# Self-attention among a tile's rows: scores computed twice, the second time transposed with the maximum subtracted

## The edit

Queries and keys are stored twice, by parity of the head: a strip of 32 features holds two heads of 16, and in each copy the other head's features of the keys are zero. The zeroed rows have one row with a one in the keys (the marker). Scores of a step are computed per strip, a matmul over 32 rows and one head's columns; VectorE writes the negated maxima, TensorE transposes them, and VectorE adds them to the queries, where they come to lie on the marker's row. The next step computes the scores again with keys and queries exchanged, so that the result is transposed and has its maximum subtracted, interleaved with the first scores of its own half tile. One exponent instruction covers the 8 heads and writes what the last matmul takes as stationary operand. The values have one more column of ones, whose products are the sums. The mask is added in both score passes. The projections of later groups move into the steps, and each is evacuated twice, once per parity.

The core of the diff (added lines of the shared class and of the loop in two of the stages):

```diff
...
+    STRIP, HD, JS = 32, 16, 4
...
+        self.q, self.keys = (s.sb(f"{name}_by_parity", [P, DC, 2, B * T]) for name in ("queries", "keys"))
+        self.q_max = s.ring("queries_and_max", 2, [P, 2, n])
+        self.top, self.pT = s.ring("neg_max", 2, [P, 2 * P]), s.ring("probsT", 3, [P, 8, n])
+        self.values = s.ring("values_and_one", 3, [P, value_heads, self.HD + 1])
+        self.out, self.inverse = s.ring("heads_out", 3, [P, D]), s.ring("inverse_sums", 2, [P, 8])
+        self.parity, self.scaled_parity, self.marker = (s.sb(name, [P, 2]) for name in (
+            "head_parity", "scaled_parity", "max_row"))
...
+    def scores_of(self, slot, n):
+        return slot[0:n].rearrange("p b (a x) -> p (b a) x", a=2)[:, :, 0:2 * n]
+    def tensor_scores(self, step, cols, wait_inputs, between=None):
+        pe, two = self.k.nc.tensor, self.two
+        parts = []
+        if self.halves(step):
+            n, c = self.width_of(step // 2), step % 2
+            slot = two.claim(pe, ("scores", step))
+            wait_inputs(step // 2)
+            parts.append((slot, n, 0, lambda rows, e, c=c, cs=cols(step // 2): (self.q[rows, c, e, cs],
+                                                                               self.keys[rows, c, e, cs])))
+        if self.halves(step - 1):
+            n, c = self.width_of((step - 1) // 2), (step - 1) % 2
+            slot = two.claim(pe, ("scoresT", step - 1))
+            pe.wait_ge(*self.one.emptied(("max", step - 1)))
+            parts.append((slot, n, 1, lambda rows, e, c=c, n=n, cs=cols((step - 1) // 2): (
+                self.keys[rows, c, e, cs], self.q_max[(step - 1) % 2][rows, e, 0:n])))
+        if not parts:
+            return
+        last = {}
+        for first in range(2):
             if self.mask is not None:
...
+                for slot, n, turned, _ in parts:
+                    fixed, moving = (self.hidden, self.idents) if turned else (self.idents, self.hidden)
+                    for b in range(2):
+                        pe.matmul(self.scores_of(slot.t, n)[:, 2 * b + (first ^ turned), :], fixed[0:n, 0, 0:n],
+                                  moving[0:n, 0:2, 0:n], start=True, stop=False)
+            if first:
+                if between is not None:
+                    between()
+                pe.wait_ge(*self.strips_done.now())
+            for e in range(2):
+                for b in range(2):
+                    for slot, n, turned, operands in parts:
+                        j = 2 * b + (first ^ turned)
+                        fixed, moving = operands(slice(j * self.STRIP, (j + 1) * self.STRIP), e)
+                        last[turned] = pe.matmul(self.scores_of(slot.t, n)[:, j, e * n:(e + 1) * n], fixed, moving,
+                                                 start=self.mask is None, stop=self.mask is None or e == 1)
+            if not first:
+                last[parts[-1][2]].then_inc(self.strips_done.tick(), 1)
+        for slot, _, turned, _ in parts:
+            last[turned].then_inc(slot.full, 1)
+    def tensor_max(self, step):
+        pe, n = self.k.nc.tensor, self.width_of(step // 2)
+        bank = self.one.claim(pe, ("max", step))
+        pe.wait_ge(*self.two.emptied(("scores", step)))
+        for e in range(2):
+            ins = pe.transpose(bank.t[:, e * n:(e + 1) * n], self.top[step % 2][0:n, e * P:(e + 1) * P],
+                               self.k.ident[0:n, 0:n])
         ins.then_inc(bank.full, 1)
...
+            ins = pe.matmul(bank.t[0:n, h * w:(h + 1) * w], self.pT[step % 3][0:n, h, 0:n],
+                            self.values[i % 3][0:n, value_of(8 * half + h), :], start=True, stop=True)
...
+        act.activation(self.pT[step % 3][0:n, :, 0:n].rearrange("p (j e) t -> p j e t", e=2),
+                       self.scores_of(self.two.tile(("scoresT", step)), n).rearrange("p j (e t) -> p j e t", e=2),
+                       ACT.Exp).then_inc(self.two.free(("scoresT", step)), 1)
...
+        dve.tensor_reduce(self.top[step % 2][0:n, self.HD:2 * P - self.HD].rearrange("p (e x) -> p x e", e=2)
+                          [:, 0::self.STRIP, :],
+                          self.scores_of(self.two.tile(("scores", step)), n).rearrange("p j (e s) -> p j e s", e=2),
+                          AX.X, ALU.max, negate=True).then_inc(self.two.free(("scores", step)), 1)
+    def vector_queries(self, step, cols):
+        dve, n, key = self.k.nc.vector, self.width_of(step // 2), ("max", step)
+        dve.wait_ge(*self.one.full(key))
+        if step >= 2:
+            dve.wait_ge(*self.two.full(("scoresT", step - 2)))
+        dve.tensor_tensor(self.q_max[step % 2][:, :, 0:n],
+                          self.one.tile(key)[:, 0:2 * n].rearrange("p (e t) -> p e t", e=2),
+                          self.q[:, step % 2, :, cols(step // 2)], ALU.add).then_inc(self.one.free(key), 1)
...
+        dve.reciprocal(inverse, heads[:, :, self.HD:]).then_inc(self.inverse_done.tick(), 1)
...
+                          heads[:, :, 0:self.HD], inverse.broadcast_to([n, 8, self.HD]), ALU.mult
+                          ).then_inc(self.one.free(key), 1)
...
+            for n in range(2 * B + 3):
+                att.tensor_scores(n, cols, wait_inputs)
+                if att.halves(n - 2):
+                    att.tensor_out(n - 2, lambda h: h)
+                if att.halves(n) and n % 2 == 0:
+                    values(n // 2)
+                if att.halves(n):
+                    att.tensor_max(n)
+                prepare(n, project)
+                if last_of(n) >= 0:
+                    k.nxt.tensor(last_of(n), one)
...
+                    for e in range(2):
+                        act.activation(att.q[:, m, e, gc], one.tile(key)[:, 0:GC], ACT.Copy,
+                                       scale=att.scaled_parity[:, e:e + 1]).then_inc(one.free(key), 1)
...
+                    for e in range(2):
+                        dve.tensor_scalar(keys[:, m, e, gc], one.tile(key)[:, 0:GC], att.parity[:, e:e + 1],
+                                          att.marker[:, e:e + 1], ALU.mult, ALU.add).then_inc(one.free(key), 1)
...
+                if att.halves(n) or att.halves(n - 1):
+                    att.tensor_scores(n, cols, wait_inputs, lambda: heads(n))
+                else:
+                    heads(n)
+                if at(n, 0) >= 0:
+                    values(at(n, 0))
+                if att.halves(n):
+                    att.tensor_max(n)
+                if at(n, 4) >= 0:
+                    transposes(at(n, 4))
+                if at(n, 5) >= 0:
+                    out(at(n, 5))
+                prepare(n, project)
+                if at(n, 6) >= 0:
+                    k.nxt.tensor(at(n, 6), one)
...
```

More of the change, by code:

```diff
@@ L1073, in vector_mask, with vector_tables @@
+    def vector_tables(self):
         k, dve, n = self.k, self.k.nc.vector, self.n
[L1074 to L1087, removed]
+        for tile in self.top:
+            dve.memset(tile[:], 0.0).then_inc(self.cleared.tick(), 1)
+        for tile in self.values:
+            dve.memset(tile[:, :, self.HD:], 1.0).then_inc(self.cleared.tick(), 1)
+        dve.wait_ge(*self.head_mask_loaded.at(1))
+        dve.tensor_reduce(self.parity[:], self.head_mask[:].rearrange("p (a e) -> p e a", e=2), AX.X, ALU.add
+                          ).then_inc(self.tables_set.tick(), 1)
+        for e in range(2):
+            dve.tensor_reduce(self.marker[:, e:e + 1], k.ident[:, self.HD * (1 - e)::self.STRIP], AX.X, ALU.add
+                              ).then_inc(self.tables_set.tick(), 1)
+        dve.wait_ge(*self.tables_set.at(1))
+        dve.tensor_scalar(self.scaled_parity[:], self.parity[:], 0.25, None, ALU.mult
+                          ).then_inc(self.tables_set.tick(), 1)
+        dve.wait_ge(*self.tables_set.at(4))
+        if self.mask is not None:
+            dve.wait_ge(*self.table_loaded.at(1))
+            for tile, src in ((self.hidden, self.table), (self.idents, k.ident)):
+                dve.tensor_copy(tile[0:n], src[0:n, 0:n].unsqueeze(1).broadcast_to([n, 4, n])
+                                ).then_inc(self.mask_set.tick(), 1)
@@ L1088, in tensor_scores @@
             if self.mask is not None:
-                if step == 0 and q == 0:
+                if step == 0:
                     pe.wait_ge(*self.mask_set.at(2))
-                ins = pe.matmul(out, self.ident[0:n, 0:n], self.mask_table[0:n, :, 0:n], start=False, stop=True)
-        ins.then_inc(bank.full, 1)
[L1094 to L1103, removed]
+                for slot, n, turned, _ in parts:
[3 more added lines that the diff above has]
+                                  moving[0:n, 0:2, 0:n], start=True, stop=False)
@@ L1118, in scalar_exp @@
         act, n = self.k.nc.scalar, self.width_of(step // 2)
-        sm, p = self.small[step % 5], self.probs[step % 3]
-        S = self.two.tile(("scores", step))[0:n, :, 0:4 * n].rearrange("p q (h s) -> p q h s", h=4)
```

(189 more changed lines are left out.)

439 lines of the change are left out of this document (178 added, 261 removed).

## The program it belongs to

```python
# latent attention (c_kv projected to keys and values); the block with experts has the same softmax
attn = jnp.where(causal, jnp.einsum('bhqd,bhkd->bhqk', q, k) / sqrt(16), -jnp.inf)
attn = jax.nn.softmax(attn, axis=-1)
out = jnp.einsum('bhqk,bhkd->bhqd', attn, v)
# relative attention: one more summand, no mask
scores = (content + rel) / sqrt(16)
```

## The kernel as it stood

| | us |
|---|---|
| median of 3 runs (4053.99 to 4060.82) | 4055.15 |
| profiled execution | 4054.54 |
| its span | 4053.2 |
| TensorE matmuls busy | 3218.6 (79%) |
| VectorE busy | 2147.7 (53%) |
| ScalarE busy | 1481.0 (37%) |

### One profiled run, no edit

One profiled execution on the slowest core, in us unless ns is written; L12 is line 12 of the kernel. 1 busy time (PEld: TensorE's weight loads), 2 busy tenths in 40 slices (PEclk: granted clock), 3 DMA queues, 4 the chain that ended last, 5 costly groups with the idle time before them and its releaser, 6 DMA issues.

```text
span 4053.2 us, 61886 instructions
## 1 busy us (share of the span) xinstructions
PE 3218.6 (79%) x23302; PEld 2446.0 (60%) x23302; DVE 2147.7 (53%) x5101; ACT 1481.0 (37%) x4414; POOL 648.0 (16%) x512
## 2 busy tenths in 40 slices
PE   6995585887999998498787768826855869999996
PEld 3664473555777776255566655625843657777774
DVE  4666302664666665723566765643434755545453
ACT  1121131443444444411344444404422535555452
POOL 2332102001222322000000000030021002222231
PEclk9997697887999999788888989957877989999998
DMA  2002282001000000010000000023310010000000
GB/s 81 1 1 65 89 273 79 1 1 64 9 13 9 13 9 2 22 37 1 28 17 16 16 12 1 1 77 105 109 35 27 1 53 9 12 9 12 8 5 25
DMA packets 94133, 136.56 MB, mean 34 GB/s; under 512 B 14898, under 2 KB 72186, under 8 KB 93712
## 3 DMA queue, kind: packets, MB, share of 16 engines
q1 hardware_dynamic: 87696, 124.65, 9.7%
q0 software_dynamic: 6144, 7.96, 0.7%
HBM read 116.44 MB, written 18.02 MB: 33 GB/s over the span
## 4 chain that ended last, share of the span: by engine, by line
PE 57%; issue 15%; DVE 13%; ACT 6%; POOL 5%; DMA 2%; POOLq 1%; SPq 0%; ACTq 0%; DVEq 0%
PE bank L380 36%; PE scores L1418 3%; PE scores L1086 3%; PE bank L1444 3%; PE bank L1430 3%; PE bank L1113 3%; PE bank L1828 2%; PE bank L1101 1%; DVE keys_by_head L1136 1%; DVE o L614 1%; POOL rstd L244 1%; POOL L_expert_in L897 1%; ACT probs L1529 1%; POOL gathered L913 1%; DVE probs L1611 1%
## 5 line engine op out<-in xcount | busy, mean ns | idle before, releaser
L1681 POOL TENSOR_TENSOR probs<-probs,softmax_small 100x722 f32<-100x722 f32 x256 | 356.0, 1391 | 957.8 <-DVE softmax_small L1622 957.8
L380 PE MATMUL bank<-Wv_hi,context_hi_lo 128*128 128x512 f32 (+3 forms) x960 | 324.0, 386 | 57.2 <-DVE context_hi_lo L1558 35.4
L1125 ACT ACTIVATE probs<-scores,softmax_small 100x100 f32<-100x100 f32 (+2 forms) x720 | 240.5, 361 | 281.5 <-DVE softmax_small L1151 281.5
L380 PE MATMUL bank<-context_hi_lo,Wk_hi 128*128 128x362 f32 x1152 | 322.1, 361 | 6.7 <-DVE probsT L1977 3.7
L244 POOL TENSOR_TENSOR rstd<-rstd,minus_half 100x4 f32<-100x4 f32 x56 | 56.8, 1014 | 1472.9 <-DVE rstd L231 1472.5
L1529 ACT ACTIVATE probs<-probs,softmax_small 100x361 f32<-100x361 f32 x256 | 150.8, 591 | 290.0 <-DVE softmax_small L1611 290.0
L380 PEld LDWEIGHTS bank<-Wv_hi,context_hi_lo 128*128 128x128 f32 (+1 forms) x960 | 173.9, 185 | 103.5 <-issue 51.7
L380 PEld LDWEIGHTS bank<-context_hi_lo,Wk_hi 128*128 128x128 f32 x1152 | 194.2, 190 | 33.6 <-DVE probsT L1977 4.7
L1430 PE MATMUL bank<-ident,probs 100*128 100x100 f32 (+1 forms) x1536 | 194.0, 262 | 9.2 <-POOL probs L1681 5.0
L1444 PE MATMUL bank<-probsT,values 128*64 128x100 f32 (+1 forms) x3072 | 191.0, 259 | 12.1 <-ACT probsT L1538 10.0
L1529 ACT ACTIVATE probs<-scores,softmax_small 100x361 f32<-100x361 f32 x256 | 141.7, 560 | 141.7 <-DVE softmax_small L1616 141.7
(11 more groups left out here) (387 smaller groups left out, 7236.4 us busy)
## 6 DMA issues: line engine op xcount, KB each, us to landing
w<-in_L_ffn_W SPq DMA_DIRECT2D x32, 1024.0 KB, 6.2
contextT<-in_ctxT SPq DMA_DIRECT2D x64, 361.0 KB, 3.0
w<-in_L_ffn_moe_w SPq DMA_DIRECT2D x16, 1024.0 KB, 9.5
L_expert_in<-zero SPq DMA_DIRECT2D x8, 500.0 KB
expert_in<-L_expert_in SPq DMA_DIRECT2D x8, 500.0 KB
L_expert_out<-expert_out SPq DMA_DIRECT2D x8, 500.0 KB
L_xattn_Wq<-in_L_xattn_Wq SPq DMA_DIRECT2D x2, 1024.0 KB
L_xattn_Wo<-in_L_xattn_Wo SPq DMA_DIRECT2D x2, 1024.0 KB
```

The source lines that it names most:

```text
L380: ins = pe.matmul(out, lhsT, rhs, start=(i == 0), stop=(i == len(pairs) - 1))
L1125: ins = act.activation(p[0:n, h, 0:n], S[:, h // 4, h % 4, :], ACT.Exp, bias=sm[0:n, 1, h:h + 1], scale=0.25, accum_out=sm[0:n, 2, h:h + 1])
L1681: pool.tensor_tensor(p, p, small[n % 5][0:T, 3, :].unsqueeze(2).broadcast_to([T, 2, S2]), ALU.mult).then_inc(normalised.tick(), 1)
```

## A guess before measuring

TensorE was taken to bound the three stages; 15 us saved in the relative attention and 55 us in the other 58 steps, 70 us in all, gave 3985 us, range 3925 to 4085 (faster 0.74, same 0.07, slower 0.19).

## Timing with the edit

The kernel needs nearly the same time, 0.31% more.

The changed kernel takes 4069.64 us (4063.78 to 4073.57, 7 runs) against 4056.93 us (7 runs) of the kernel before: ratio 1.0031, 95% interval 1.0019 to 1.0042. It is 0.3% slower, where 1.7% faster had been forecast.

The account below looks back on a forecast made before the run.

Parts of the forecast that it names:

- TensorE bounds the stages: Three attention stages: TensorE sets the time, busy 24.82 of 30 us in relative attention; cheaper VectorE and ScalarE work gains little.
- strips (32 of the 128 rows, two heads) run side by side: Score matmuls of each step: 32 short instructions overlap, costing 1.6 us for both passes, about what the scores cost before.
- the slower end: Strip weight loads do not overlap, each instruction keeps 94 ns, 90 steps lose 1.4 to 1.9 us; near 4120 us, slower 0.19.
- the new path over the maximum: Serial maximum (0.99 us), small transpose and addition to queries in each step; mostly covered by value matmuls and moved projections.
- about 70 us would be saved: All steps: 0.4 to 0.5 us each in relative attention, about 1 us in the other 58; 15 + 55 us.
- its own terms: Per step: transposes 0.9 and full-height scores 1.5 us removed; strips 1.6 us and, in two stages, second mask 0.4 added.
- what counts is what a step costs TensorE: Three stages: a step's TensorE time decides, put at 5.5 us, or 6.3 us with its share of the projections.

## Afterwards

### Why the prediction was wrong

The main cause: the granted clock of TensorE fell in all three attention stages, from 0.80, 0.96 and 0.92 of 2.4 GHz to 0.73, 0.83 and 0.70. By length times clock (an estimate, since waits do not shrink with the clock), the stages need 79 us less at the full clock than before, 510 instead of 589 us; the missing clock adds 97 us, and the kernel ends 0.3% slower, 4069.64 us against 4056.93 us. It is shown by putting the clock back without taking anything away: with one more, useless matmul of 128 rows by 512 columns in each step the kernel took 4032.3 us, 0.8% less than the 4064.49 us of the kernel before beside it, and the latent and the relative attention went from 217.0 and 247.9 us to 192.8 and 206.7 us, at clocks of 1.00 and 0.95. The useless matmuls alone were busy for 34.0 us in the latent attention, which leaves 158.8 us for the rest; length times clock had said 217.0 x 0.73 = 158.4.

**That TensorE bounds the stages: right.** VectorE's and ScalarE's busy time in the three stages fell by 152 and 143 us, and the stages still got 18 us longer in all; with TensorE's clock raised, two of the three got shorter.

**That strips (32 of the 128 rows, two heads) run side by side, 1.6 us a step for both score passes: right, and cautious.** Four strip matmuls start within 20 ns, and with the useless 512-column matmul in place, at a clock of 0.98, 800 instructions or 25 steps were busy for 30.69 us, 1.2 us a step. Full-height matmuls in their place took 80.74/803 x 32 = 3.2 us a step at the full clock. The Trainium skill, "TensorE: Matmul & The Clock Gate", section "Measured speedup vs the span model", gives 3.07 for four tiles of 32 rows with 512 columns; here, with 100 columns against full-height matmuls, the gain was 3.2/1.2 = 2.6.

**That the slower end would come by weight loads that do not overlap: it did not.** The strips took 1.2 us a step and not the 3.0 us of that case. (The forecast put its end near 4120 us; 90 steps at 1.4 to 1.9 us more give 4111 to 4156 us.) Nor did the new path over the maximum do it: in the relative attention TensorE's waits fell from 41.9 to 34.4 us in all, although the wait for the maximum is the largest of them with 20.8 us.

**That about 70 us would be saved: right in work, in part by luck, and wrong in time.** The 79 us at the full clock are that saving. But the forecast had 15 us in the relative attention and 55 us in the other two, and by length times clock it was 34 and 45 us. For those two its own terms give 0.9 + 1.5 - 1.6 - 0.4 = 0.4 us a step and not the 1 us that it used; the difference has no term.

**The step that failed** is the unspoken one under "what counts is what a step costs TensorE": all prices came from stretches of the kernel before in which the clock was 0.89 to 1.00, and the sum kept that clock for a loop made of other instructions. The clock was not among the rivals, although it was 0.80 over the latent attention already before the change. Two stretches of 30 us of the relative attention that ran at 1.00 run at 0.61 and 0.84 after the change, and the value matmuls, the same but for one more column, went from 94 to 125 ns each; with full-height score matmuls beside them, at a clock of 1.00, they were back at 94.

Which part of the change lets the clock fall is shown in part. With the strip matmuls of the relative attention made full height, one after the other, their busy time went from 37.6 to 80.7 us in 180 us, the clock from 0.70 to 0.99, and the stage from 247.9 to 239.1 us: more than twice the time for the scores cost nothing. So in this stage the strips let it fall; whether by their 32 rows, by running side by side or by taking so little time was not separated (a run with the strips in another order changed neither how they ran nor the clock), and in the other two stages no run replaced them.

The projections between the steps, wide and over all rows, hold the clock up. In the changed kernel the latent attention runs at 0.85 up to its last projection of queries and keys and at 0.53 behind it, the block with experts at 0.97 and 0.67, the relative attention at 0.74 and 0.62. With the projections put back ahead of the loops, the kernel took 4168.62 us, 2.8% more than the kernel before; the latent attention lost 61.6 us, the block with experts 30.3 and the relative attention, which keeps other projections in its loop, 4.3 us. The steps of the latent attention then ran at 0.50 for 210 us on end.

A busy engine is no safeguard: in those 210 us at 0.50 TensorE's matmuls were busy for 195.68 us. The Trainium skill, "TensorE: Matmul & The Clock Gate", section "What's actually happening", says that the default state is throttled and that activity releases it; the trace agrees in that added matmuls raised the clock of the relative attention from 0.70 to 0.95, but a busy share of 93% stood beside a clock of 0.50. What exactly lets the clock rise stays open; no run here settles it.

### What to carry to other kernels

When a change replaces wide, full-height matmuls by many short ones, count the granted clock as a term of its own: length times clock tells, stage by stage, whether work was saved and what the clock took back. Dense matmuls that have to be done anyway, like the projections here, are worth spreading among the thin ones; taking them out of the loop made the changed kernel 2.5% slower (from 1.0031 to 1.0281 of the time before). If the clock has fallen, one extra wide matmul a step is a cheap test of whether it is the cause.

### What the runs showed of the hardware that was not expected

- Useless work made a kernel faster: with a 128 x 512 f32 matmul added to each of 90 steps the time went from 1.0031 to 0.9921 of the kernel before.
- TensorE can stay at 1.2 GHz for 210 us while its matmuls are busy for 93% of the time and no wait is longer than 0.7 us.
- The order of strip matmuls in the program does not decide whether they run side by side: with four matmuls of one strip in a row, the trace still shows four starting within 40 ns of each other, alternating between the two outputs.
- The clock followed the wide projections within one stage: 0.97 up to the last of them in the block with experts, 0.67 in the steps behind it.
